# Fetching a sixth far column with ScalarE, eight rows ahead of each of sixteen parts

### What is the reference?

```
final_scores, pk_idx = jax.lax.top_k(score, FINAL_TOPK)        # 16 of 256
final_indices = jnp.take_along_axis(index, pk_idx, axis=-1)
final_scores = jax.nn.softmax(final_scores, axis=-1)
...
ind = indices + offsets[None, None, :, None]                   # table row, 16384 per head
k = jnp.einsum('bnhk,bnhkd->bnhd', kv_scores, keys_table[ind])
v = jnp.einsum('bnhk,bnhkd->bnhd', kv_scores, values_table[ind])
```

### Which lines change?

One more column is far: six, at other heads of tile 1 (heads 3, 5, 7 in place of 4 and 6). The sixth, head 7 of tile 1, is fetched by ScalarE, eight rows ahead of each of parts 6 to 21 of a batch. GpSimd issues 250 gathers per batch in place of 251. ScalarE signals when it has read the line of addresses, and SyncE waits for that before the next line is written over it. To make room, the index sums are written over the positions that they come from (`fidx = fpf`).

```diff
-    FAR = ((0, 0), (0, 2), (0, 4), (1, 4), (1, 6))
+    FAR = ((0, 0), (0, 2), (0, 4), (1, 3), (1, 5), (1, 7))
+    FAR_ACT, FAR_ACT_FROM, FAR_ACT_REGS = 5, 6, 8
...
-        fidx = sb("fidx", [P, H, K])
+        fidx = fpf
...
                 sp.wait_ge(S["far_out"], b * 32 + 16 * (t + 1))
+                if t and after(b, 0):
+                    sp.wait_ge(S["far_read"], b)
                 sp.dma_start(far_line[t], far_dram[t][:, :].rearrange("g p -> (g p)").unsqueeze(0)).then_inc(S["far_in"], 16)
...
+            def fetch_rows(b, p0):
+
+                if p0 == 0:
+                    act.wait_ge(S["far_in"], b * 32 + 32)
+                    act.sem_inc(S["far_turn"], 1)
+                    if after(b, 0):
+                        act.wait_ge(S["part_added"], b * (PARTS * CH))
+                    act.sem_inc(S["far_turn"], 1)
+                g = FAR_ACT - NFAR[0]
+                line = far_line[1].rearrange("o (g p) -> o g p", g=NFAR[1])
+                fetched = len(act_groups)
+                act_groups.append(p0)
+                with ExitStack() as regs:
+                    far_at = [regs.enter_context(act.register(f"act_far{fetched}_{k}")) for k in range(FAR_ACT_REGS)]
+                    act.load(far_at, line[:, g, p0:p0 + FAR_ACT_REGS])
+                    for k in range(FAR_ACT_REGS):
+                        v = act.snap(far_at[k], donate=True, min_val=0, max_val=(H * NKV - 1) * ROW * 4)
+                        act.dma_start(far[p0 + k:p0 + k + 1, FAR_ACT, :].bitcast(mybir.dt.uint8),
+                                      table_bytes[bass.ds(v, ROW * 4)].unsqueeze(0)
+                                      ).then_inc(far_arrived[FAR_ACT][p0 // (P // 2)], 16)
+                if p0 + FAR_ACT_REGS == P:
+                    act.sem_inc(S["far_read"], 1)
+
             def gather(b, p):
                 for n in range(CH * PARTS):
                     (t, h), part = chunk(b, n // PARTS), n % PARTS
+                    turn = n * 2 // PARTS - FAR_ACT_FROM
+                    if n * 2 % PARTS == 0 and 0 <= turn < P // FAR_ACT_REGS:
+                        fetch_rows(b, turn * FAR_ACT_REGS)
                     act.wait_ge(S["f_weights"], b * 2 + (t + 1))
```

More of the change, by code:

```diff
@@ L276, in build_program @@
         for name in ("w_front", "w_loaded", "s_pool", "s_act", "s_pe", "s_dve_a", "s_dve_w", "dve_step",
-                     "pool_turn", "dve_turn", "pe_turn", "far_turn"):
+                     "pool_turn", "dve_turn", "pe_turn", "far_turn", "far_read"):
             S[name] = ctx.enter_context(nc.semaphore(name))
@@ L474, in _ @@
             sp.wait_ge(S["pe_turn"], NB)
-            sp.wait_ge(S["far_turn"], NB * (T + len(FAR)))
+            sp.wait_ge(S["far_read"], NB)
+            sp.wait_ge(S["far_turn"], NB * (T + len(FAR) + 1))
         @block.gpsimd
@@ L557, in copy @@
                 return act.activation(dst, src, ACT.Copy)
+            act_groups = []
+            def fetch_rows(b, p0):
[19 more added lines that the diff above has]
+                    act.sem_inc(S["far_read"], 1)
             def gather(b, p):
```

### What does the profiler show before the change?

How to read it: one execution, slowest core, us unless ns; L and a number is a source line. 1 busy time by engine, 2 the same in 40 slices (tenths; PEclk the granted TensorE clock), 3 DMA queues, 4 the chain that set the end, 5 groups by cost and what they waited for, 6 DMA issues and landing times.

```text
span 10502.0 us, 163967 instructions
## 1 busy us (share of the span) xinstructions
PE 7391.9 (70%) x35104; PEld 6057.7 (58%) x35104; DVE 5882.3 (56%) x23118; ACT 4378.3 (42%) x11010; POOL 7667.0 (73%) x8058
## 2 busy tenths in 40 slices
PE   2677777776777776777776777677777767777776
PEld 2455565655566555565555656555656556665564
DVE  5465555655555655556655556655556655556532
ACT  1444444444444444444444444444444444443441
POOL 3777777777777777777777777777777777777771
PEclk6788888888888888888878888888888888887886
DMA  3444444444444444444444444444444444444430
GB/s 83 107 109 110 108 112 109 108 111 110 110 109 109 109 110 109 109 108 110 110 108 111 110 109 109 110 110 109 111 108 108 110 110 110 110 108 107 110 108 27
DMA packets 494561, 1119.37 MB, mean 107 GB/s; under 512 B 178711, under 2 KB 234330, under 8 KB 493403
## 3 DMA queue, kind: packets, MB, share of 16 engines
q0 software_dynamic: 385536, 1053.28, 38.3%
q1 hardware_dynamic: 107866, 54.13, 2.0%
HBM read 1102.53 MB, written 4.28 MB: 105 GB/s over the span
## 4 chain that ended last, share of the span: by engine, by line
POOL 54%; issue 20%; PE 15%; ACT 4%; DMA 3%; SPq 3%; DVE 2%; POOLq 0%; ACTq 0%; DVEq 0%
POOL ring L538 54%; PE bank L717 7%; PE wide L717 7%; DMA ring<-in_tables,idx 3%; ACT ring L566 3%; SPq L410 2%; SPq L407 1%; PE wide L846 0%; PE wide L921 0%; POOLq L534 0%; ACT att L638 0%; ACT qT L557 0%; ACT att L636 0%; POOLq L535 0%; ACT att L557 0%
## 5 line engine op out<-in xcount | busy, mean ns | idle before, releaser
L538 POOL DMA_INDIRECT ring<-in_tables,idx x8032 | 7660.9, 954 | 2634.3 <-issue 2500.2
L717 PE MATMUL bank<-ring,ident 128*128 128x256 f32 x16064 | 4513.6, 445 | 1542.1 <-ACT ring L566 1352.0
L566 ACT ACTIVATE ring<-ring,wgt 128x256 f32<-128x256 f32 x8032 | 3309.7, 495 | 3928.7 <-DMA ring<-in_tables,idx 3897.8
L717 PEld LDWEIGHTS bank<-ring,ident 128*128 128x128 f32 x16064 | 3592.9, 228 | 2345.4 <-ACT ring L566 1423.4
L1082 DVE COPY kv<-bank 128x256 f32<-128x256 f32 x512 | 215.3, 423 | 1336.9 <-PE bank L717 1318.1
L557 ACT ACTIVATE att<-wide 128x512 f32<-128x512 f32 (+2 forms) x384 | 232.4, 605 | 1215.8 <-PE wide L717 645.5
L1187 DVE TENSOR_TENSOR sim<-sim,bank 128x800 f32<-128x800 f32 x512 | 505.3, 987 | 17.7
L1189 DVE TENSOR_REDUCE fidx<-sim 128x16 f32<-128x800 f32 x512 | 504.8, 986 | 17.7
L1184 DVE TENSOR_TENSOR sim<-fp,bank 128x800 f32<-128x800 f32 x512 | 503.3, 983 | 9.1
L717 PE MATMUL wide<-att,in_s 128*128 128x64 f32 (+1 forms) x2560 | 479.6, 386 | 23.2 <-ACT qT L557 23.2
L1214 DVE TENSOR_TENSOR att<-wide,causal 128x384 f32<-128x384 f32 x256 | 130.9, 553 | 649.4 <-PE wide L717 645.7
(11 more groups left out here) (249 smaller groups left out, 8933.3 us busy)
## 6 DMA issues: line engine op xcount, KB each, us to landing
far<-in_tables SPq DMA_DIRECT2D x20480, 1.0 KB
ring<-in_tables,idx POOLq DMA_INDIRECT x8032
adja<-in_adj SPq DMA_DIRECT2D x32, 256.0 KB
adjc<-in_adj SPq DMA_DIRECT2D x32, 256.0 KB
xa<-in_x SPq DMA_DIRECT2D x32, 128.0 KB
out_x<-res SPq DMA_DIRECT2D x32, 128.0 KB, 2.1
in_s<-in_inT SPq DMA_DIRECT2D x1, 2336.0 KB
fcd_s<-in_fcdT SPq DMA_DIRECT2D x1, 1024.0 KB
```

The source lines that it names most:

```text
L538: pool.indirect_dma_start(out=ring[:, n % RING, k, :], out_offset=None, in_=tables, in_offset=bass.IndirectOffsetOnAxis(ap=idx[p][:, t, s: ...
L566: last = act.activation(ring[:, n % RING, k, :], ring[:, n % RING, k, :], ACT.Copy, scale=wgt[p][:, t, s:s + 1])
L717: return pe.matmul(out_, lhsT, rhs, start=start, stop=stop)
```

### How long did it take before?

| | |
|---|---|
| median of 3 runs | 10501.34 us (10500.67 to 10503.61) |
| profiled execution | 10503.75 us, span 10502.0 us |
| busy: PE / DVE / ACT / POOL | 7391.9 (70%) / 5882.3 (56%) / 4378.3 (42%) / 7667.0 (73%) us |
| granted TensorE clock, mean | 0.811 |
| chain that ended last | POOL 54%, issue 20%, PE 15%, ACT 4%, DMA 3%, SPq 3% |

### What was expected?

The prediction took GpSimd's gathers to bound the kernel: 10501 us, minus 40 for one gather fewer per batch, plus about 8 for delays at places without slack, gives 10469 us, with 10448 to 10570 us expected 8 times in 10.

### Faster or slower?

Run time stayed within half a per cent, down by 0.18%.

The kernel takes 10479.67 us after the change (median of 20 runs, 10470.6 to 10493.22) against 10500.33 us (20 runs, 10489.67 to 10510.21): a ratio of 0.9982, 95% interval 0.9975 to 0.9988, or 20.7 us less. A second comparison gave 0.9983 (0.9974 to 0.9992). The profiled execution took 10474.69 us.

What follows compares the result with a forecast made beforehand.

Steps and rivals of the forecast that it cites:

- within 0.2%: Whole kernel: time after the change within 0.2% of the time before; chance 0.18.
- the band of larger gains: Whole kernel: faster by over 0.2%; chance 0.56.
- GpSimd sets the pace, and a gather is worth 1.25 us: GpSimd: 251 gathers at 1.25 us fill 314 us of each batch; one fewer saves 40 us in 32 batches.
- A group of eight costs ScalarE 3.3 to 4.5 us, and fits into its idle time before the scaling.: ScalarE: 16 groups per batch, about 60 us of roughly 190 us idle; gaps before scaling average 3.8 us.
- The indices are just in time.: Tile 1's row is read back at 5286.6 us; ScalarE is at the sixth part at 5288.7 us.
- About 8 us come back at the places without slack.: GpSimd's no-slack waits for TensorE: half a microsecond's delay per batch returns 16 us; the sum took about 8.
- The way to the other side: ScalarE's groups delay GpSimd at two no-slack points by 3 us per batch, 96 us: 10557 us; slower by over 0.2%, 0.26.

Runs made afterwards that it cites:

- the first run with the late start in the first batch: The change with ScalarE's groups of row issues begun at part 10 instead of part 6 in the first batch alone: 10434.38 us, ratio 0.9931 to the kernel before.

### Why was the prediction right, and which term was mis-sized?

**The outcome and its main cause.** The forecast was 10469 us, and 10479.67 us was measured, inside the range given, with a smaller gain than its sum: 20.7 us in place of 32. That is 0.18% of the time, just inside the band "within 0.2%", to which the forecast gave 0.18, and not in the band of larger gains, to which it gave 0.56. The cause of the gain is one gather less on GpSimd, which sets the pace: 1.25 us per batch, 40 us in 32 batches. With the same new places but the sixth column left to GpSimd the kernel took 10499.66 us against 10505.99 us for the kernel before, within the noise. With the gather put back (ScalarE's rows still fetched, but not used) and the first wait described below left out, the changed kernel took 25.9 us more, where 40 - 14.5 = 25.5 us is the sum of the two (10506.53 against 10480.62 us, one comparison). The main cause of the part that went missing is one wait in the first batch: ScalarE stands 25.9 us ahead of part 6 until the line of addresses of tile 1 has been read back (issued at 244.7 us), and GpSimd's idle time at the first gather of part 10 grows from 11.7 to 31.8 us. Put alone into the kernel before, that wait cost 14.5 us (10511.96 against 10497.49 us); taken out of the changed kernel, by beginning ScalarE's groups at part 10 in the first batch alone, it gave back 17 us in one comparison (ratio 0.9966 in place of 0.9982). In ten traces the first batch took 382 to 388 us in the four kernels with the wait and 367 to 372 us in the six without.

**GpSimd sets the pace, and a gather is worth 1.25 us.** Right. Batches in which GpSimd has no wait ahead of part 28 took 315.6 to 317.1 us before and 314.1 to 316.0 us after.

**"A group of eight costs ScalarE 3.3 to 4.5 us, and fits into its idle time before the scaling."** Right in kind, too high in size: 2.6 us of issue, and scaling held back by 3.0 us, where a group stands alone; others are issued while ScalarE scales. With the rows issued and not used the batches in the middle were no longer than before (316.0 and 317.4 us against 317.5 us).

**"The indices are just in time."** This is the step that failed. It was read from one batch in the middle, and there it held: the line is sent for at 5276.6 us and ScalarE issues its first row at 5281.8 us. In the first batch VectorE has the addresses of tile 1 at 222.4 us, SyncE writes them to DRAM at 224.4 us, issues 48 rows of tile 0 for 18.5 us, and only then reads the line back, at 244.7 us, while ScalarE reaches part 6 at 223.8 us. In the second batch ScalarE stood 29.3 us once more, and GpSimd 5.7 us. A row of the middle can't show what the start does.

**"About 8 us come back at the places without slack."** This is the mis-sized term, and it was put at the wrong place. Half a microsecond per batch is 16 us; the sum took 8 of them and gave no reason. In the two traces the account is: 40 us for the gathers; back come 17 us in batch 1, 4 in batch 2, 8 in batch 32 and 2 outside, 31 in all, and 20 us are won in the 29 batches between, against the expectation. Together that is 29 us less in the profiled pair, where the medians have 20.7. So 11 us net came back in that pair, close to 8, because two terms that the forecast lacked, 31 us at the ends and 20 us the other way in the middle, nearly cancel; that closeness is luck. Of the 8 us of batch 32 part is not ScalarE's: with five columns at the new places and no issue by ScalarE that batch was already 3.4 us longer than before, and in all eight traces with the new places it took 320.3 to 324.6 us.

**The way to the other side, ScalarE's groups delaying scaling, addition and GpSimd by 3 us per batch.** The mechanism exists, but not ahead of parts 6 to 21. With all groups four parts later TensorE's input projection, a run of 96 matmuls ahead of the additions that GpSimd waits for, began 3.2 us later in the mean batch, GpSimd's waits ahead of part 28 came to 104 us in place of 21 us, and the kernel took 10535.71 us, 1.003 of before, although its first two batches were 20.5 us shorter.

**What stays open.** GpSimd's wait ahead of part 28 is not the same from one run to the next. With the same code in the batches after the first it came to 2.8 and 26.8 us (the groups begun at part 10 in the first batch, two comparisons), 21.3 and 30.0 us (the change, two comparisons), 7.9 and 39.4 us (rows fetched and not used, with either start in the first batch). It goes with the moment at which the input projection begins. In the trace of the kernel before, the wait follows that start, counted from the batch's first gather, with a correlation of 0.94 over 30 batches. In the eight traces with the new places (in one of them ScalarE issues nothing, 37.0 us) the mean start orders the totals too, but for two pairs of neighbours: 251.8 us (7.9 us of wait), 252.0 (2.8), 252.6 (26.8), 252.7 (21.3), 252.8 (30.0), 252.9 (37.0), 253.1 (39.4) and, with all groups four parts later, 255.9 (104.1). What moves the start by a microsecond between runs of the same code wasn't found. The two lowest totals, 2.8 and 7.9 us, are both from chip 0, and the other totals of kernels in which ScalarE issues rows are from other comparisons, so the chip is a rival that no run settles. So whether the change itself won the 20 us in the middle stays open, and of the two ratios of the kernel with the groups begun at part 10 in the first batch, 0.9931 and 0.9966, the first can't be taken as the worth of that start. That the first wait is what it costs rests on the wait alone, which cost 14.5 us within one comparison, and on the length of the first batch in every trace. An order of SyncE's queue in which the line is read back ahead of the 48 rows was not tried.

### What carries over to other kernels?

When work moves to an engine that runs its queue in order, look up when its input is first ready in the first pass of the pipeline, not only in a pass in the middle: a wait that is absent in 30 batches out of 32 can cost half of a small gain. Look then at the queue that delivers the input: an order that harmed nobody while only its own engine used the line (48 rows, 18.5 us, between writing and reading back) becomes a wait once a second engine needs it. The number of buffers alone doesn't say how much of a stand is passed on: with the same ring of four, a stand of 25.9 us in the first batch lengthened GpSimd's idle time by 20.1 us and one of 29.3 us in the second batch by 5.4 us. And an engine with 58% of its time idle has places where groups of 3 us are free and others, four parts further, with which a batch took 3.0 us more in the mean.

### What did the runs show of the hardware?

ScalarE's queue issues row transfers while an activation still runs, which had not been expected: after the change a group spreads into the scaling of a part.

```profile
5302.24 1.30 ACT L598 ACTIVATE ring<-ring,wgt 128x256 f32<-128x256 f32 x3 [5.62 <-DMA ring<-in_tables,idx]
5303.31 0.48 ACTq L582 DMA_DIRECT2D far<-in_tables  x1
5303.45 0.89 ACT L598 ACTIVATE ring<-ring,wgt 128x256 f32<-128x256 f32 x2
5303.89 0.52 ACTq L582 DMA_DIRECT2D far<-in_tables  x2
```

A second issuing queue did not slow the first: in the middle of the run SyncE's 48 rows beside ScalarE's groups took 18.14 us (from 5278.25 us), and 18.08 us before (from 5288.26 us). The Trainium skill (DMA: Bandwidth & Descriptors, "Issuing engines are not separate DMA queues") says that transfers started by several engines run on the same DMA engines, and that starting them from several only saves the issuing sequencer's time. The traces agree with the second point: the mean rate is 107 GB/s in both kernels, and what the change gains is issue time on GpSimd. Which DMA engines carried the rows of either queue no run here shows.

The same 96 matmuls of the input projection took 17.0, about 14.6 or 9.1 us from batch to batch in the kernels before and after, with a granted clock of 0.50, 0.58 to 0.60 or 1.0 over them: all at 1.2 GHz, partly at 2.4 GHz, or all at 2.4 GHz. Where GpSimd waits for the addition behind them, its gather starts 6.0 to 7.5 us after their end. In the kernel before this decides which batches have the wait: of 30, the 22 in which the matmuls took 17.0 us had 1.1 to 4.1 us of it, and the other eight had none. It doesn't decide it alone: in the first run with the late start in the first batch, in 26 of 30 batches they took 17.0 us, and only two batches had more than 0.1 us of wait.
